# Row maxima of twelve heads beside the FFN, value products between the scores, and another order of the layer norm's work

## The diff under test

- The maxima are split 12 and 4 (before: 8 and 8). Heads 0 to 11 of the next batch are made beside the FFN, 48 units in the places where 32 stood; heads 12 to 15 are made beside the scores of heads 2 to 5. For the first batch, 48 units are made ahead of the loop, between other products.
- `pv(1)`, `pv(2)` and the turns stand between pairs of scores.
- The output product writes one bank for each of the four token tiles and signals each; VectorE takes a tile's statistics between the two operations of the next tile's update, and the moments right behind. The last residue of the next batch's keys comes behind the normalisation.
- GpSimd adds the bias to the next batch's `x` before the third parts of its queries and keys, and the last two third parts wait until the normalisation has been made. The next batch's value product waits for the updates.
- The first block of the FFN makes the products of the high part of `h` for gate and up together, chunk by chunk. ScalarE has a Silu of one column ahead of the FFN's first operation.
- Ahead of the loop, the DMAs that stack queries and keys are issued before those of the FFN's weights.

The core of the diff; left out are the same sizes written into other operations:

```diff
@@ constants
+MAX_HEADS = ((0, 12), (12, H0))
+MAX_BANK = (0, 7)
+
+WO_BANK = (6, 7, 0, 1)
...
@@ SyncE: order of the DMA issues
+            stack(0)
             sp.dma_start(wgate, chunks(wgate_d)).then_inc(s["in_ffn"], 16)
             sp.dma_start(wup, chunks(wup_d)).then_inc(s["in_ffn"], 16)
             sp.dma_start(wdown, chunks(wdown_d)).then_inc(s["in_ffn"], 16)
-            stack(0)
...
@@ GpSimd: third parts of Q and K, and the loop over batches
                     if i == 2 and ln is not None:
                         ln_pool(ln)
+                        pool.wait_ge(s["xhat_ready"], NT * (ln + 1))
                     pool.wait_ge(s["a_p2"], 4 * b + i + 1)
                     gp.tensor_tensor(parts[:, i, 2, :], resid[:, i, :], parts[:, i, 1, :], ALU.subtract)\
...
             with pool.Fori(0, B - 1) as b:
                 third_max_part(b, 1)
                 ln_pool(2 * b + 1)
+                residual_bias(b + 1, NT * (2 * b + 2))
                 third_parts(b + 1, 2 * b + 2)
-                residual_bias(b + 1, NT * (2 * b + 2))
                 third_max_part(b + 1, 0)
             third_max_part(B - 1, 1)
...
@@ ScalarE
-                    if h == HG:
+                    if h == 6:
                         max_parts(b, 1)
                     act.wait_ge(s["a_s2"], H0 * b + h + 1)
                     if h >= 8:
...
                 if more:
                     qk_part(b + 1, 1, 1)
                     qk_part(b + 1, 2, 0)
+                    qk_part(b + 1, 2, 1)
                     qk_part(b + 1, 3, 0)
-                    qk_part(b + 1, 2, 1)
+
+            def b_all(b, more):
+
+                ac.activation(rsum1[:, 0, 0:1], scT[:, 0, 0, 0:1], ACT.Silu)
+                h_out(b, s["b_xT"], s["b_h"], 0, 6, 8, h0_hi, s["h_high"])
+                if more:
                     qk_part(b + 1, 3, 1)
-
-            def b_all(b):
-                h_out(b, s["b_xT"], s["b_h"], 0, 6, 8, h0_hi, s["h_high"])
                 ffn_act(b, 8, sgT, "b")
...
@@ VectorE: attention of one batch
             def a_core(b, more):
-                head_maxima(b, 1, (6, 7), 0, 32)
+                head_maxima(b, 1, (6, 7), 0, 4 * (H0 - MAX_HEADS[1][0]))
                 max_resid(b, 1)
-                if more:
-                    ln_stats(2 * b + 1, (b + 1) * NT)
                 for n in range(4):
                     if more and n == 2:
                         ln_apply(2 * b + 1, (b + 1) * NT)
                     dve.wait_ge(s["a_pv"], 4 * b + n + 1)
                     v.tensor_copy(oTs[:, n % 2, :], ps[:, 6, :]).then_inc(s["a_oT"], 1)
+                    if more and n == 0:
+                        ln_stats(2 * b + 1, (b + 1) * NT)
                     if more and n == 3:
...
+                def stats_of(t):
+                    dve.wait_ge(s["a_x"], 1 + NT * b + t + 1)
+                    ln_tiles(b * NT, t, t + 1)
+
+                gate = gates_bc[:, bass.ds(G0 + 2 * b, 1), :].rearrange("p a e -> p (a e)")
                 for t in range(NT):
-                    dve.wait_ge(s["a_o"], 2 * b + t // 2 + 1)
-                    x_update(b, NT * b + t, ps[:, t // 2, (t % 2) * E:(t % 2 + 1) * E], G0 + 2 * b,
-                             s["a_tmp"], s["a_x"], t % 2, NT * b + t)
-                dve.wait_ge(s["a_x"], 1 + NT * b + NT)
+                    dve.wait_ge(s["a_o"], NT * b + t + 1)
+                    v.scalar_tensor_tensor(out=utmp[:, t % 2, :], in0=ps[:, WO_BANK[t], 0:E], scalar=4.0, in1=gate,
+                                           op0=ALU.mult, op1=ALU.mult).then_inc(s["a_tmp"], 1)
+                    if t >= 1:
+                        stats_of(t - 1)
+                    dve.wait_ge(s["a_tmp"], NT * b + t + 1)
+                    xt = x_all[:, bass.ds((NT * b + t) * E, E)]
+                    v.tensor_tensor(xt, xt, utmp[:, t % 2, :], ALU.add).then_inc(s["a_x"], 1)
+                stats_of(NT - 1)
+                ln_moments(2 * b + 2 if more else 2 * B - 1)
...
@@ VectorE: before the loop, and the loop
+            units = 4 * MAX_HEADS[0][1]
+            head_maxima(0, 0, (0, 1, 4, 5), 0, 24)
             for u in range(2):
                 gate_rows(u)
+            head_maxima(0, 0, (0, 1, 4, 5), 24, 40)
             dve.wait_ge(s["modT_ps"], 3)
             mod_out(0, 6)
             mod_out(1, 0)
-            head_maxima(0, 0, (0, 1, 4, 5), 0, 32)
+            head_maxima(0, 0, (0, 1, 4, 5), 40, units)
             max_resid(0, 0)
             dve.wait_ge(s["in_wo0"], 32)
...
             dve.wait_ge(s["in_x"], 16 * (B - 1))
             with dve.Fori(0, B - 1) as b:
                 a_core(b, True)
-                ln_stats(2 * b + 2, b * NT)
                 resid_of(b + 1, 2)
-                resid_of(b + 1, 3)
                 dve.wait_ge(s["a_xT"], KE * (b + 1) + KE)
                 ln_apply(2 * b + 2, b * NT)
+                resid_of(b + 1, 3)
                 v_out(b + 1, 0)
                 v_out(b + 1, 1)
                 lower_part(s["b_h"], b, h0_hi, h0_lo)
-                ffn_dve(b, 8, gT, sgT, "b", G0 + 1, between=lambda u0, u1: head_maxima(b + 1, 0, (0, 1), u0, u1),
+                units = 4 * MAX_HEADS[0][1]
+                ffn_dve(b, 8, gT, sgT, "b", G0 + 1,
+                        between=lambda u0, u1: head_maxima(b + 1, 0, (0, 1), u0 * units // 32, u1 * units // 32),
                         after_up=lambda: max_resid(b + 1, 0))
...
@@ TensorE: ffn_up
+                    if in_parts is not None and f == 0:
+
+                        for c in range(KE):
+                            pe.wait_ge(s["h_high"], KE * b + c + 1)
+                            for i, w in enumerate((gw, uw)):
+                                for a in w:
+                                    mm(ps[:, 2 + i, :], a[:, c, 0:P], in_parts[0][:, c, :],
+                                       start=(c == 0 and a is w[0]), stop=False)
+                        pe.wait_ge(s[k + "_h"], KE * b + KE)
+                        if between is not None:
+                            between(0)
+                            between(1)
+                        pe.wait_ge(s["h_low"], KE * b + KE)
...
-                            if in_parts is not None and f == 0 and i == 0 and 1 <= m < KE:
-                                pe.wait_ge(s["h_high"], KE * b + m + 1)
-                            if in_parts is not None and f == 0 and i == 0 and m == KE:
-                                pe.wait_ge(s[k + "_h"], KE * b + KE)
-                            if in_parts is not None and f == 0 and i == 0 and m == 2 * KE:
-                                pe.wait_ge(s["h_low"], KE * b + KE)
+                            if in_parts is not None and f == 0 and m < 2 * KE:
+                                continue
                             last = mm(ps[:, 2 + i + 2 * (f % 3), :], a[:, c, f * P:(f + 1) * P], h[:, c, :],
                                       start=(m == 0), stop=(m == n - 1))
                             if m == n - 1:
                                 last.then_inc(s[k + done], 1)
-                            if between is not None and (m + 1) % (n // 2) == 0:
-                                between(4 * f + 2 * i + (m + 1) // (n // 2) - 1)
+                            if between is not None and (m + 1) % (n // 2) == 0 and (f > 0 or m == n - 1):
+                                between(4 * f + 2 * i + (m + 1) // (n // 2) - 1 if f > 0 else 2 + i)
...
@@ TensorE: the value projection of the next batch, turn_max, km_scores
-            def project_v(b):
+            def project_v(b, after=None):
                 for t in range(NT):
+                    if after is not None and t % 2 == 0:
+                        pe.wait_ge(s["a_x"], 1 + NT * after + t // 2 + 1)
...
             def turn_max(b, g):
-                pe.wait_ge(s["a_max"], 64 * b + 32 * g + 32)
-                tr(ps[0:32, (0, 7)[g], 0:P], rowmax[:, HG * g:HG * g + HG, :].rearrange("p h t -> p (h t)"),
-                   ident[:, :]).then_inc(s["a_mT"], 1)
+                h0, h1 = MAX_HEADS[g]
+                pe.wait_ge(s["a_max"], 64 * b + 4 * h1)
+                tr(ps[0:P, MAX_BANK[g], 0:P], rowmax[:, NT * h0:NT * h0 + P], ident[:, :]).then_inc(s["a_mT"], 1)
...
-                    if h % HG == 0:
-                        pe.wait_ge(s[f"a_mrow{h // HG}"], 48 * b + 48)
+                    for g, (h0, h1) in enumerate(MAX_HEADS):
+                        if h == h0:
+                            pe.wait_ge(s[f"a_mrow{g}"], 48 * b + 48)
...
@@ TensorE: attention of one batch
                 km_scores(0)
+                km_scores(1)
                 pe.wait_ge(s["a_vc"], 2 * b + 2)
                 pe.wait_ge(s["b_x"], NT * b + 1)
-                max_units(b, 1, (6, 7), 0, 4)
-                for h in range(1, HG):
-                    km_scores(h, lambda i, h=h: max_units(b, 1, (6, 7), 4 * h + i, 4 * h + i + 1))
+                for h in range(2, 6):
```

(115 more changed lines are left out.)

1 line of the change is left out of this document (removed).

## What the kernel has to compute

```python
h = layernorm(x) * (1 + ca) + sa
q, k, v = h @ Wq, h @ Wk, h @ Wv                  # 16 heads of 16
scores = causal(q @ k.T) + slope * (j - i)        # per head, 512 x 512
ctx = softmax(scores / 4) @ v
x = x + ga * (ctx @ Wo + bo)
h = layernorm(x) * (1 + cb) + sb
x = x + gb * ((silu(h @ w_gate.T) * (h @ w_up.T)) @ w_down.T)   # 1024 hidden
```

## Baseline

| | before |
|---|---|
| median of three runs | 1170.73 us (1169.68 to 1172.21) |
| profiled execution, its own time | 1170.86 us |
| its span in the profile | 1169.1 us |
| TensorE, matmuls (PE) | 1030.4 us busy (88%) |
| VectorE (DVE) | 589.3 us busy (50%) |
| ScalarE (ACT) | 373.8 us busy (32%) |
| GpSimd (POOL) | 158.6 us busy (14%) |

### Its profile

The page is one execution under the profiler, slowest core; times in us unless marked ns, Lnnn a source line. Parts: engine busy times, 40 slices in busy tenths (PEclk is TensorE's granted clock), DMA queues, the critical chain, the costliest instruction groups (busy, mean ns, idle before and its releaser), DMA issues.

```text
span 1169.1 us, 16061 instructions
## 1 busy us (share of the span) xinstructions
PE 1030.4 (88%) x5675; PEld 725.5 (62%) x5676; DVE 589.3 (50%) x1261; ACT 373.8 (32%) x671; POOL 158.6 (14%) x146
## 2 busy tenths in 40 slices
PE   6679897989889986979999999999999999999990
PEld 4335574556455644857877787787778655666660
DVE  4563647454655443535746655574655453222234
ACT  2135214421532252335424542533453121111110
POOL 2040100110020000012003102200310005000015
PEclk9789899989998997989999999999999999999995
DMA  9731200110021003100000000000030652111104
GB/s 314 171 107 37 72 2 1 54 54 1 1 77 30 1 2 144 72 10 1 1 1 1 18 0 0 18 0 0 0 126 1 248 183 72 36 45 45 45 31 148
DMA packets 44968, 63.48 MB, mean 54 GB/s; under 512 B 7186, under 2 KB 37778, under 8 KB 44414
## 3 DMA queue, kind: packets, MB, share of 16 engines
q1 hardware_dynamic: 42292, 55.78, 15.2%
q0 software_dynamic: 2640, 7.21, 1.9%
HBM read 38.38 MB, written 11.82 MB: 43 GB/s over the span
## 4 chain that ended last, share of the span: by engine, by line
PE 68%; DVE 15%; ACT 7%; issue 7%; POOL 1%; DMA 1%; DVEq 0%; SPq 0%; POOLq 0%; ACTq 0%
PE ps L1219 13%; PE ps L1488 8%; PE ps L1232 7%; PE ps L1648 7%; PE ps L1561 5%; PE ps L1665 3%; PE ps L1553 3%; PE ps L1283 3%; PE ps L1302 3%; DVE arena L852 2%; ACT arena L665 2%; PE ps L1326 2%; DVE ssq L961 2%; DVE arena L970 2%; PE ps L1501 2%
## 5 line engine op out<-in xcount | busy, mean ns | idle before, releaser
L852 DVE TENSOR_REDUCE arena<-ps 128x1 f32<-128x512 f32 (+3 forms) x256 | 119.7, 488 | 63.3 <-PE ps L1285 57.3
L1488 PE MATMUL ps<-arena_parts,gates_bc_parts 128*128 128x512 f32 x384 | 109.8, 408 | 4.3 <-DVE arena L970 3.7
L565 ACT ACTIVATE arena<-ps 128x1280 f32<-128x1280 f32 x64 | 77.5, 1236 | 99.9 <-PE ps L1328 99.9
L1283 PE MATMUL ps<-arena 99*128 99x512 bf16 (+3 forms) x256 | 81.7, 327 | 20.6 <-DVE arena L852 10.0
L762 DVE SCALAR_TENSOR_TENSOR utmp<-ps,gates_bc 128x256 f32<-128x256 f32 x64 | 27.0, 421 | 133.4 <-PE ps L1561 72.2
L1219 PE MATMUL ps<-arena_parts,gates_bc_parts 128*128 128x512 f32 x256 | 89.6, 441 | 0.8 <-ACT arena_parts L522 0.7
L475 POOL TENSOR_TENSOR rnorm<-ssq,minus_half 128x8 f32<-128x8 f32 x32 | 52.7, 1648 | 241.1 <-DVE ssq L964 241.1
L1488 PEld LDWEIGHTS ps<-arena_parts,gates_bc_parts 128*128 128x128 f32 x384 | 69.5, 190 | 24.6 <-DVE arena L970 9.3
L1648 PE MATMUL ps<-arena,gates_bc 128*128 x184 | 82.9, 593 | 0.5 <-ACT gates_bc L711 0.5
L665 ACT ACTIVATE arena<-ps,nmax 128x192 f32<-128x192 f32 (+1 forms) x128 | 50.3, 404 | 93.7 <-DVE nmax L948 93.7
L1326 PE MATMUL ps<-arena 102*128 102x512 bf16 (+3 forms) x256 | 66.3, 305 | 8.0 <-DMA arena<-arena 5.2
(11 more groups left out here) (183 smaller groups left out, 1919.3 us busy)
## 6 DMA issues: line engine op xcount, KB each, us to landing
arena<-arena SPq DMA_DIRECT2D x96, 128.0 KB, 2.4
arena<-in_gu SPq DMA_DIRECT2D x8, 1024.0 KB, 14.3
WA<-in_dn SPq DMA_DIRECT2D x8, 512.0 KB, 12.4
routed_rows<-arena SPq DMA_DIRECT2D x23, 128.0 KB, 1.8
gates_bc<-routed_rows SPq DMA_DIRECT2D x23, 128.0 KB, 1.9
routed_out<-gates_bc POOLq DMA_DIRECT2D x23, 128.0 KB, 2.0
x_all<-in_x SPq DMA_DIRECT2D x4, 512.0 KB, 11.1
arena<-in_wkv SPq DMA_DIRECT2D x1, 2048.0 KB
```

The source lines that it names most:

```text
L565: ac.activation(probs[:, h % 8, :], banks(3 * (h % 2), 3)[:, 0:KM], ACT.Exp, scale=float(D0) ** -0.5).then_inc(s["a_exp"], 1)
L852: v.reduce_max(rowmax[:, h:h + 1, qt], ps[:, banks_of[u % len(banks_of)], 0:(qt + 1) * P], AX_X)\
L1283: mm(ps[:, bank, 0:(qt + 1) * P], qst[0:MAX_ROW, h, qt * P:(qt + 1) * P], kst[0:MAX_ROW, h, 0:(qt + 1) * P], start=True, stop=False)
L1488: last = mm(ps[:, bank + half, :], h[:, c, t * P:(t + 1) * P], w[:, c, col + half * 512:col + half * 512 + 512], start=(i == 0), stop=(i = ...
```

## Timing with the edit

Change in run time: -3.9%.

The changed kernel takes 1124.53 us (median; 1122.96 to 1127.26), against 1170.77 us before: 46.2 us less, a ratio of 0.9607 with a 95% interval from 0.9582 to 0.9631.

A forecast was written before the change was run, and what follows sets the result against it. The prediction took VectorE's unbroken 16.51 us of 32 reductions to hold layer 0's attention, with transposes waiting on the normalisation in the tail. Attention -36, FFN +14, tail and clock -23, start-up +8 gave -37 us: 1134 us, range 1115 to 1150.

The forecast's parts named there:

- Attention: Layer 0's attention: sixteen of VectorE's 32 reductions leave and value products move between scores; 9 us less per batch, 36 us in four.
- Sixteen units in the FFN: FFN up products: 3.2 us of TensorE's work plus 1.5 us of waits on VectorE; 4.7 us in three batches, 14 us more.
- Start-up: Ahead of the loop: 16 more units cost 8 us, and little comes back from issuing the stacking DMAs before the weights' loads.
- Tail: Attention to FFN: normalisation wait 4 us, first block 1.5, clock 1.5; 7 us less in three batches, 2 in the last.
- Layer 1, nothing: Layer 1: no change claimed, since layer 0 alone changes.
- The way in which the kernel could have ended slower: FFN: VectorE cannot keep up, 25 us return; start-up 12 us, attention gives 5 a batch, tail nothing: 1188 us; slower 0.05.

## Afterwards

### Why the prediction was right, and where it was short

The forecast was 1134 us (1115 to 1150), and 1124.53 us was measured: right in direction and inside the range, with 37 us forecast and 46.2 us gained. The main cause of the outcome is the tail between the attention and the FFN, with the clock behind it: in the old kernel GpSimd's work beside VectorE's normalisation made it 5.08 us long in place of 1.38, TensorE waited 4.08 us for it, and TensorE's clock fell to half. With the whole attention undone and the rest of the change kept, the kernel took 1139.27 us, so 31.8 us of the gain need no attention change. Of these the new order ahead of the loop gives 3.6 us; nearly all the rest is the tail and the up products behind it. The attention itself became 30.8 us shorter, about as much, but it gave back 11.5 us in the FFN and 6 us or more ahead of the loop; its net share is the other 14.7 us. That the sum came within 10 us is in part luck: the attention gave 5 us less than forecast, and the tail 6 us more.

In what follows a unit is one block of a head's scores, four to a head, of which VectorE takes the row maxima.

- **Attention, 9 us a batch by sixteen fewer units (8.3 us of VectorE's run) and better places for the value products.** The mechanism was right, the size a little high: 7.3 to 8.0 us a batch, 30.8 us in four, where 36 us were forecast. VectorE's run of maxima fell from 16.51 to 8.26 us. With the split kept and only the value products put back the attention took 30.76 us and the kernel 1130.44 us: the split shortens the attention by 6.5 us of 37.2, not by the whole 8.3, and the places by another 1.5 us, 5.9 us in the kernel. With both undone the kernel took 1139.27 us, so the split gives 8.8 us net of what it costs elsewhere. With the split alone undone it took 1145.23 us, worse than both undone: TensorE then waits 2.33 us in each batch for the DMA of head 8's maxima, which one value product does not cover.
- **Sixteen units in the FFN, 4.7 us a batch: 3.2 us of TensorE's work and 1.5 us of waits.** The work was right, the waits too high: the up products take 35.2 us with 48 units and 31.4 us with 32 at the same full clock, 3.8 us for sixteen. TensorE's busy time grows from 31.38 to 34.59 us there, its idle time by 0.6 us. The forecast had read the old up products as 33.1 us, from a row that begins 2.1 us behind their start; they took 35.2 us. VectorE, busy for 26.7 of 35.2 us, keeps up.
- **Start-up, 8 us more, of which little comes back.** 6.0 us in the profiled execution: the first exponential moved from 64.28 to 70.26 us. In three other profiled kernels with the same start-up it stood at 66.75, 68.08 and 68.17 us, so 2.5 to 6.0 us, and the term was too high. With 32 units in the new order it stood at 60.72 us: the sixteen units cost 6.0 to 9.5 us, as forecast, but the new order gives 3.6 us back, against the forecast. TensorE's first unit began at 33.99 in place of 43.49 us, and waited 1.32 us for the stacking DMAs in place of 7.22.
- **Tail, 7 us in three batches and 2 us in the last: the term that was mis-sized.** The mechanism was right: GpSimd's two third parts and bias stood beside the normalisation. It measured 4.7 us from the output product to the first up product and 3.8 us in the up products, 8.5 us a batch, and 3.4 us in the last batch: 29.0 us where 23 us were forecast. The forecast gave 3 us to the first block and the clock together, and they gave 3.8. GpSimd's order alone, put into the old kernel, took it from 1170.89 to 1151.24 us. There the transposes come about 3.7 us earlier and, with the clock full, the up products fell from 35.2 to 32.7 us. Of the remaining 1.3 us to 31.4 the new first block, in which gate and up products of the high part stand together, gives 0.8 us at the full clock; the other 0.5 us are not assigned, and ScalarE's early Silu was never run alone. With the old first block alone put back the changed kernel took 1132.22 us: 0.8 us longer up products in the batch whose clock stayed full, 2.4 us in the two in which it fell.
- **Layer 1, nothing.** 1.6 us less between the two profiled executions, with no line changed there. In the profiled executions of all eight kernels of this document the same stretch took 683.2 to 685.7 us, so this is scatter and no gain. The profiled execution after was also the slowest of its four, 2.7 us above their median, so the stages sum to 43.8 us and not to 46.2.

Why VectorE was slow: in the old kernel's second batch the four equal operations took 414, 1246, 1235 and 2423 ns; of GpSimd's work beside them the two third parts took 1215 and 1196 ns, and the bias 2380 ns. In the old kernel's last batch, where GpSimd has no work beside them, they took 1.38 us together:

```profile
454.45 1.38 DVE L757 TENSOR_SCALAR xhat<-x_all,mean,rstd 128x256 f32<-128x256 f32 x4 [1.14 <-POOL rstd L415]
```

With GpSimd set beside the normalisation in the new kernel they took 4.24 us and the kernel 1131.63 us; without it 1.38 us. The Trainium skill, "SBUF — State Buffer", section "Who interferes with whom", says that VectorE and GpSimd share one pair of ports, which a VectorE instruction in a mode with two ports (`tensor_scalar`, the operation here, can enter one) and one of GpSimd hold only in turn, each for the whole instruction, while the other blocks. The trace agrees: each of the three that were held is about as long as GpSimd's operation beside it, 2423 ns against 2380 for the longest. That it is the port and not something else of GpSimd's was not tried apart.

The way in which the kernel could have ended slower (VectorE unable to keep up beside the FFN) did not occur: its reductions take 0.52 us a unit, and the up products grew by 3.8 us and not by 8.3.

The parts do not add up exactly. Removed from the changed kernel, GpSimd's order costs 7.1 us and the first block 7.7 us; alone on the old kernel GpSimd's order gives 19.7 us. In the old kernel the order took away a wait of TensorE and, in two batches of three, the whole stretch at half clock behind it; taken out of the changed kernel it brought back a wait of 1.65 us, and the clock stayed at 1.00. So what one part gives depends on whether another leaves the clock full. The early signal of each output tile and the statistics inside the updates were not run alone. GpSimd's order accounts for 4.1 of the tail's 4.7 us, which leaves them about 0.6 us a batch; in the last batch, where GpSimd stood in nobody's way, the tail became 1.2 us shorter.

### What to carry to other kernels

When one engine's unbroken run of work holds a stretch, look for another stretch where that engine has room, and price the move by the other engine that must serve it there: here 8.3 us a batch left VectorE's run and 3.8 us came back on TensorE. Before splitting work, look for equal instructions that differ in length: here that was a neighbour's work, and reordering the neighbour's queue gave 19.7 us. Price a wait of TensorE as the wait plus what the matmuls behind it lose if the clock falls: the old first block cost 0.8 us in the batch whose clock stayed full, and 2.4 us in the two in which it fell.

### What the runs showed of the hardware that was not expected

- The granted clock of TensorE is 1.00 or 0.50 (2.4 or 1.2 GHz), and its fall does not go by the length of one wait. In the old kernel the clock fell within a wait of 4.08 us and stayed at 0.50 for about 10 us; one of 1.65 us, with the bias set beside the normalisation in the new kernel, left it full; two of 0.64 and 0.84 us around two matmuls, with the old first block, were followed by 0.50 in two batches of three and by 1.00 in the third, with the same instructions.
- Not every VectorE operation is slowed by GpSimd. In the changed kernel GpSimd's third part (1.16 us at 223.05) stands beside three reductions from PSUM that take 1.36 us together, and three such reductions without it, at 225.76 us, take 1.37 us; the normalisation from SBUF to SBUF, with GpSimd set beside it, took 4.24 us in place of 1.38.
